# Cross-attention scores as 64-row matmuls, one per head, and the routed metadata copy on another engine

## The chip, the cores and the metric

The kernel runs on one NeuronCore of a Trainium2 chip. The metric is the device time of one execution in microseconds (us). TensorE multiplies matrices, VectorE (DVE), ScalarE (ACT) and GpSimd (POOL) work on elements, and SyncE (SP) issues most of the transfers. Data lies in SBUF and PSUM, each with 128 partitions; a matmul writes to a bank of PSUM.

## What is computed

A transformer layer on 16 sequences of 100 tokens, 256 channels: a cross-attention with 16 heads of 64 over a context of 361 tokens, then a feed-forward layer with one shared expert and seven routed experts, of which each token takes one.

```
h   = layernorm(x)
q   = h @ Wq                    # [16, 100, 16 heads, 64]
k,v = ctx @ Wkv                 # [16, 361, 16 heads, 64]
p   = softmax(q @ k.T * 64**-0.5)
x   = x + (p @ v) @ Wproj + bproj
h   = layernorm(x)
shared = swiglu(h, sw1, sw2, sw3)
e, w   = top-1 expert and its probability of sigmoid(h @ router_w.T + bias)
routed = w * swiglu(h, ew1[e], ew2[e], ew3[e])
x   = x + (0.5 * shared + routed) / (0.5 + w)
```

## The kernel before

Everything is written out engine by engine, with semaphores between them, so each engine runs its own list in order.

**Attention.** The unit of work is a step: one sequence b and one pair g of heads (0 to 7), so 16 x 8 = 128 steps, numbered n. The steps run through `each_step`. Since K and Q of a pair are projected eight steps ahead of their use, and V one sequence ahead, TensorE has in every step n, in this order:

- scores of n (line 616), into two PSUM banks, one for each head;
- the values product of n-2 (line 631), head 0 into PSUM partitions 0 to 63 and head 1 into 64 to 127: each uses 64 of the array's columns (column-tiled). It is 6 calls, in fp32, which is two passes for each call, so 12 instructions;
- the output projection of n-3 (line 642) and the transposes of the probabilities of n-1 (line 650);
- in the last pair of a sequence (g = 7) the transposes of x (line 594), in the first (g = 0) the router product (line 600), in the six between a part of V (line 558);
- K and Q of n+8 into the one bank `ps_kq`: line 547 for K (5 matmuls), line 549 for Q (2 calls, 4 instructions). Ahead of it TensorE waits for `kq_lo_ready`, which DVE gives when it has taken the part before out of that bank.

**Precision.** Most products are split. A number is rounded to the format fp32r (hi) and the rest (lo) is kept, and lo*hi + hi*lo + hi*hi are summed. For the scores K is kept as `kT`: for each head 128 partitions, the first 64 with hi of its 64 dimensions, the last 64 with lo. Q is kept twice, in both halves. So one 128-row matmul makes q*(hi + lo), and two for each head, with q_lo and q_hi, make all four terms: 4 matmuls a step, each 362 columns wide.

The work between projection and scores for one pair: ACT (`kq_hi`) copies hi of K for each head (line 812, 2 instructions of 64 partitions) and Q for each head into both halves (line 817, 4 instructions); then it raises `kq_hi_ready`. It waits for `q_ready` before the copies of Q, as `q_raw` has two buffers. POOL (`split_q`, lines 453 and 455) makes q_hi and q_lo. DVE (`kq_lo`, line 1005) makes lo of K, 2 instructions, and raises `kq_lo_ready`. ACT's other work in a step is the two exponentials (line 847), o_hi (line 852), the copy of V (line 823) and in g = 7 the copies of transposed x (lines 836 and 837), for which the router product waits. The first eight pairs are made ahead of step 0, in four banks in turn (line 587).

**Feed-forward.** The shared expert runs in chunks of four sequences. Then come the routed tiles of 128 tokens, 15 here. In tile t TensorE transposes the tokens of t+1 (line 749), makes the up product of t (line 771), the down product of t-1 (line 782), and the transposes of the hidden values of t (line 790). ACT, in the same tile: the copies of transposed hidden values (lines 936 and 937), hi of the up weights of t+1 (line 917, 2 instructions), then silu (lines 955 and 956) when the up product of t is there. DVE and POOL each make half of lo of the up weights (lines 1245 and 518). DVE then copies the 128x2 metadata of the tile, `meta_in` to `meta` (line 1284), multiplies silu with the up product (lines 1286 and 1287), and finishes tile t-1 (lines 1264 to 1267), which POOL adds to the output by a scattered transfer (line 509).

Of the kernel before, what the change touches and what calls it, by code (L numbers as in the profile page):

```python
# [6 lines left out]
F32 = mybir.dt.float32  # L7
# [27 lines left out]
Q_AT = 384  # L35
# [49 lines left out]
def build(nc, x, ylay, wq, wkv, wproj, bproj, eye, router, rbias, experts, consts, out):  # L85
    xs_dram = nc.dram_tensor("xs_dram", (NTX * T, XW), F32, kind="Internal").ap()
    with ExitStack() as ctx:
# [50 lines left out]

        kT = sb("kT", [128, H, LKE], F32R)
        q_hi = sb("q_hi", [128, H, LQ], F32R)  # L140
        q_lo = sb("q_lo", [128, H, LQ], F32R)
        o_hi = sb("o_hi", [128, 2, LQ], F32R)
# [13 lines left out]
        x1T = sb("x1T", [128, CC, LQ])  # L156
        q_raw = sb("q_raw", [128, 2, 2, LQ])
        zeros = sb("zeros", [128, XW])
# [250 lines left out]
        def _(pool):  # L409
# [39 lines left out]
            def split_q(n1, g):  # L449

                pair = slice(2 * g, 2 * g + 2)
                pool.wait_ge(kq_hi_ready, n1)
                pool.tensor_tensor(q_hi[:, pair, :], q_raw[:, g % 2], one[:].unsqueeze(2).broadcast_to([128, 2, LQ]), ALU.mult).then_inc(q_hi_ready, 1)  # L453
                pool.wait_ge(q_hi_ready, n1)
                pool.tensor_tensor(q_lo[:, pair, :], q_raw[:, g % 2], q_hi[:, pair, :].bitcast(F32), ALU.subtract).then_inc(q_ready, 1)  # L455

# [84 lines left out]
        def _(pe):  # L541
# [61 lines left out]
            def step(it, u):  # L603
# [3 lines left out]
                if steps_left(it, u):  # L607

                    if past(n, 0):
                        pe.wait_ge(exp_done, n)  # L610
                    if not more or not past(n, 0):
                        pe.wait_ge(kq_lo_ready, n + 1)
                    pe.wait_ge(q_ready, n + 1)
                    for h in range(2):
                        for m, qq in enumerate((q_lo, q_hi)):
                            last = pe.matmul(ps_s[:LQ, h, 0:LKE], qq[:, 2 * g + h, :], kT[:, 2 * g + h, :], start=m == 0, stop=m == 1)  # L616
                    last.then_inc(scores_ready, 1)
# [178 lines left out]
        def _(act):  # L796
# [11 lines left out]
            def kq_hi(n1, g, acc=ps_kq):  # L808

                act.wait_ge(kq_in_psum, n1)  # L810
                for h in range(2):
                    act.activation(kT[0:64, 2 * g + h, :], acc[64 * h:64 * h + 64, 0:LKE], ACT.Copy)  # L812
                if not (isinstance(n1, int) and n1 < 3):
                    act.wait_ge(q_ready, n1 - 2)
                for h in range(2):
                    for half in range(2):
                        last = act.activation(q_raw[64 * half:64 * half + 64, g % 2, h, :], acc[64 * h:64 * h + 64, Q_AT:Q_AT + LQ], ACT.Copy, scale=SCALE)  # L817
                last.then_inc(kq_hi_ready, 1)

# [111 lines left out]
            def routed(t, par, last=False):  # L931
# [21 lines left out]
                if past(t, 0):  # L953
                    act.wait_ge(rh_ready, t)
                act.activation(silu[:, 0:IM], ps_flat[:, 0:IM], ACT.Silu)
                act.activation(silu[:, IM:I], ps_flat[:, 2 * IM:2 * IM + IR], ACT.Silu).then_inc(rsilu_ready, 1)
# [4 lines left out]
        def _(dve):  # L961
# [39 lines left out]
            def kq_lo(n1, g, acc=ps_kq):  # L1001

                dve.wait_ge(kq_hi_ready, n1)
                for h in range(2):
                    last = dve.tensor_tensor(kT[64:128, 2 * g + h, :], acc[64 * h:64 * h + 64, 0:LKE], kT[0:64, 2 * g + h, :].bitcast(F32), ALU.subtract)  # L1005
                last.then_inc(kq_lo_ready, 1)

# [261 lines left out]
            def routed(t, par, last=False):  # L1269
# [10 lines left out]

                dve.wait_ge(xsT_ready, t + 1)
                if past(t, 1):
                    dve.wait_ge(ry_ready, t - 1)
                dve.tensor_copy(meta[:, par, :], meta_in[:, par, :])
                dve.wait_ge(rsilu_ready, t + 1)
# [50 lines left out]
```

## Time and profile before

| | |
|---|---|
| three runs, median | 925.9 us (925.48 to 926.18) |
| the profiled execution, whole | 923.9 us |
| its span, first to last instruction | 922.1 us |
| mean granted TensorE clock | 0.975 of full speed |
| TensorE busy | 841.8 us (91%) |
| DVE, ACT, POOL busy | 609.5, 597.8, 516.6 us |
| setup, weights and first K, Q, V | 0 to 41 us |
| attention | 41 to about 666 us |
| shared expert, routing | to 774 us |
| routed tiles | 774 to 922 us |

TensorE's busy time counts overlapping matmuls by modelled ends, so 91% doesn't say that it runs at its limit; the starts of its instructions do. Where an engine waits, the profile names who released it.

### The profile page before, as it was taken

Reading aid. Unit: us, or ns where it says so; the run is one execution under the profiler, and the core shown is the slowest. Engines: PE = TensorE matmul, PEld = TensorE weight load, DVE = VectorE, ACT = ScalarE, POOL = GpSimd, SP = SyncE. Lnnn points to the kernel's source line nnn. Section 1 sums busy time; section 2 is a strip of 40 time slices with the busy share of each in tenths; the row PEclk is TensorE's granted clock in tenths of the full one; section 3 lists DMA queues with packets and bytes.
Section 4 is the critical chain, followed back from the end, with each engine's and each line's share of the span. In section 5 each row is a group of like instructions: output and inputs, shape, how many; then the busy total and the mean of one; then the engine's idle time right before and its main releaser. Section 6 shows DMA issues by size and latency. Waiting matters only on the chain.

```text
span 922.1 us, 18136 instructions
## 1 busy us (share of the span) xinstructions
PE 841.8 (91%) x6110; PEld 728.8 (79%) x6111; DVE 609.5 (66%) x1205; ACT 597.8 (65%) x1710; POOL 516.6 (56%) x544
## 2 busy tenths in 40 slices
PE   7699999999999999999999999997869997988884
PEld 5688888888888888888888888886658886767673
DVE  3487766667676667767677666766566454787772
ACT  3887777777777787777777877785322233445442
POOL 3676666667566666666666666553362511455553
PEclk9899999999999999999999999998879999999998
DMA  8900000000000000000000000000061203711111
GB/s 265 290 18 2 17 2 17 7 13 16 0 16 0 16 16 0 16 0 16 16 0 16 0 0 0 1 1 1 15 277 36 83 25 129 310 22 33 20 25 16
DMA packets 17440, 40.39 MB, mean 44 GB/s; under 512 B 2322, under 2 KB 13338, under 8 KB 16122
## 3 DMA queue, kind: packets, MB, share of 16 engines
q1 hardware_dynamic: 13664, 35.82, 11.6%
q0 software_dynamic: 3184, 3.30, 2.0%
q10 hardware_dynamic: 554, 0.78, 0.3%
q8 instruction: 21, 0.34, 0.2%
q14 instruction: 17, 0.14, 0.1%
HBM read 32.06 MB, written 8.16 MB: 44 GB/s over the span
## 4 chain that ended last, share of the span: by engine, by line
PE 70%; ACT 12%; DVE 9%; issue 5%; DMA 1%; POOL 1%; ACTq 0%; DVEq 0%; POOLq 0%
PE ps L558 12%; PE ps L547 12%; PE ps L631 7%; PE ps L616 7%; PE ps L650 6%; PE ps L549 6%; PE ps L642 5%; PE ps L698 5%; ACT q_raw L817 4%; PE ps L771 4%; ACT kT L812 3%; PE ps L728 3%; PE ps L782 2%; DVE kT L1005 2%; PE ps L790 1%
## 5 line engine op out<-in xcount | busy, mean ns | idle before, releaser
L468 POOL TENSOR_TENSOR probs<-probs,rinv 100x722 f32<-100x722 f32 x128 | 178.2, 1392 | 57.9 <-DVE rinv L1040 57.6
L812 ACT ACTIVATE kT<-ps 64x362 fp32r<-64x362 f32 x256 | 120.0, 469 | 92.9 <-PE ps L549 91.2
L1005 DVE TENSOR_TENSOR kT<-ps,kT 64x362 fp32r<-64x362 f32 x256 | 136.6, 533 | 64.1 <-ACT q_raw L817 62.2
L1035 DVE TENSOR_REDUCE nmax<-ps 100x2 f32<-100x722 f32 x128 | 116.0, 907 | 91.1 <-PE ps L616 91.1
L453 POOL TENSOR_TENSOR q_hi<-q_raw,one 128x200 fp32r<-128x200 f32 x128 | 66.8, 522 | 167.9 <-ACT q_raw L817 167.8
L847 ACT ACTIVATE probs<-ps,nmax 100x361 f32<-100x361 f32 x256 | 142.1, 563 | 22.5 <-DVE nmax L1035 19.8
L817 ACT ACTIVATE q_raw<-ps 64x100 f32<-64x100 f32 x512 | 127.3, 249 | 5.9
L1051 DVE COPY pT<-ps 121x600 f32<-121x600 f32 x128 | 100.1, 782 | 5.7 <-PE ps L650 2.0
L650 PE MATMUL ps<-ident,probs 100*121 100x100 f32 x768 | 102.0, 269 | 0.0
L616 PE MATMUL ps<-kT,q_lo 128*100 128x362 f32 x256 | 93.0, 363 | 5.9 <-ACT probs L847 5.7
L631 PEld LDWEIGHTS ps<-pT,v_sb 121*64 121x64 f32 x1536 | 70.7, 138 | 34.6 <-issue 30.3
L631 PE MATMUL ps<-pT,v_sb 121*64 121x100 f32 x1536 | 95.8, 260 | 2.2 <-DVE o_lo L1055 2.0
L650 PEld LDWEIGHTS ps<-ident,probs 100*121 100x121 f32 x768 | 95.0, 189 | 0.5 <-POOL probs L468 0.4
L518 POOL TENSOR_TENSOR w_up_lo<-w_ex,w_up_hi 128x1408 fp32r<-128x1408 f32 x16 | 52.4, 3278 | 74.1 <-ACT w_up_hi L917 36.6
L455 POOL TENSOR_TENSOR q_lo<-q_raw,q_hi 128x200 fp32r<-128x200 f32 x128 | 78.9, 616 | 10.0
L616 PE MATMUL ps<-kT,q_hi 128*100 128x362 f32 x256 | 84.4, 330 | 0.0
L823 ACT ACTIVATE v_sb<-ps 121x512 f32<-121x512 f32 x96 | 57.6, 600 | 32.3 <-PE ps L558 32.3
L549 PE MATMUL ps<-xnT,wq_sb 128*128 (+1 forms) x512 | 75.1, 269 | 0.0
L549 PEld LDWEIGHTS ps<-xnT,wq_sb 128*128 128x128 f32 x512 | 74.2, 191 | 0.0
L547 PE MATMUL ps<-ya_hi,w_lo 128*128 128x362 f32 x128 | 45.8, 357 | 15.4 <-DVE kT L1005 14.5
L847 ACT ACTIVATION_READ_ACCUMULATOR probs<-ps,nmax 100x1 f32 x256 | 51.1, 200 | 0.0
L558 PE MATMUL ps<-w_hi,ya_lo 128*121 128x512 f32 x96 | 45.6, 475 | 4.1 <-POOL yb_hl L428 4.1
(167 smaller groups left out, 1944.7 us busy)
## 6 DMA issues: line engine op xcount, KB each, us to landing
w_ex<-experts SPq DMA_DIRECT2D x7, 2176.0 KB, 12.7
y_raw<-ylay SPq DMA_DIRECT2D x15, 364.0 KB, 3.1
xs_dram<-zeros SPq DMA_DIRECT2D x1, 2838.0 KB, 21.5
w_sh<-experts SPq DMA_DIRECT2D x1, 2176.0 KB, 12.7
xs<-xs_dram SPq DMA_DIRECT2D x16, 129.0 KB, 2.2
w_sh<-wkv SPq DMA_DIRECT2D x2, 1024.0 KB, 7.3
out<-x_sb SPq DMA_DIRECT2D x4, 400.0 KB
x_sb<-x SPq DMA_DIRECT2D x3, 400.0 KB
```

The source lines that it names most:

```text
L468: pool.tensor_tensor(probs[:, buf, :, 0:LKV], probs[:, buf, :, 0:LKV], rinv[:, buf, :].unsqueeze(2).broadcast_to([LQ, 2, LKV]), ALU.mult). ...
L547: pe.matmul(acc[:, 0:LKE], w[:, 0, a, cols], y[:, par, 0:LKE], start=i == 0, stop=i == 4)
L549: last = pe.matmul(acc[:, Q_AT:Q_AT + LQ], wq_sb[:, k, cols], xnT[:, k, bass.ds(b * LQ, LQ)], start=k == 0, stop=k == CC - 1)
L558: last = pe.matmul(acc[:KT, :], y[:, par, rows], w[:, 1, a, cols], start=m == 0, stop=m == 4)
L616: last = pe.matmul(ps_s[:LQ, h, 0:LKE], qq[:, 2 * g + h, :], kT[:, 2 * g + h, :], start=m == 0, stop=m == 1)
L631: last = pe.matmul(ps_o[64 * h:64 * h + 64, 0:LQ], v_sb[:, pv, j, cols], pT[:, buf, j, h, :], start=j == 0, stop=j == NKT - 1)
L650: last = pe.transpose(ps_t[:KT, h, j * LQ:(j + 1) * LQ], probs[:, 1 - buf, h, j * KT:(j + 1) * KT], ident[:LQ, :LQ])
L812: act.activation(kT[0:64, 2 * g + h, :], acc[64 * h:64 * h + 64, 0:LKE], ACT.Copy)
L817: last = act.activation(q_raw[64 * half:64 * half + 64, g % 2, h, :], acc[64 * h:64 * h + 64, Q_AT:Q_AT + LQ], ACT.Copy, scale=SCALE)
L847: last = act.activation(probs[:, buf, h, 0:LKV], ps_s[:LQ, h, 0:LKV], ACT.Exp, bias=nmax[:, buf, h:h + 1], scale=1.0, accum_out=rsum[:, bu ...
L1005: last = dve.tensor_tensor(kT[64:128, 2 * g + h, :], acc[64 * h:64 * h + 64, 0:LKE], kT[0:64, 2 * g + h, :].bitcast(F32), ALU.subtract)
L1035: dve.tensor_reduce(nmax[:, buf, :], ps_s[:LQ, :, 0:LKV], AX.X, ALU.max, negate=True).then_inc(nmax_ready, 1)
```

## The change

The layout of K and Q for the scores is the one in which the projection leaves them: head 0 of the pair in partitions 0 to 63, head 1 in 64 to 127. hi and lo of K are two tiles, `kT_hi` and `kT_lo`. The scores become three terms (lo*hi, hi*lo, hi*hi) of 64 rows for each head, so 6 matmuls of 64x100 weights and 362 columns, in pairs that use the upper and the lower half of the array's rows and write to two banks (row-tiled). ACT's part of a pair is 2 instructions, DVE's 1, POOL's two are half as wide. The term lo*lo is dropped. `between` only fills the room that is left. In a routed tile the copy of the metadata goes from DVE to ACT, just ahead of silu, with its two waits.

```diff
@@ -136,9 +136,11 @@
-        kT = sb("kT", [128, H, LKE], F32R)
-        q_hi = sb("q_hi", [128, H, LQ], F32R)
-        q_lo = sb("q_lo", [128, H, LQ], F32R)
+        kT_hi = sb("kT_hi", [128, PAIRS, LKE], F32R)
+        kT_lo = sb("kT_lo", [128, PAIRS, LKE], F32R)
+        q_hi = sb("q_hi", [128, PAIRS, LQ], F32R)
+        q_lo = sb("q_lo", [128, PAIRS, LQ], F32R)
+        sb("between", [128, 2 * PAIRS * LQ])
@@ -154,7 +156,7 @@
-        q_raw = sb("q_raw", [128, 2, 2, LQ])
+        q_raw = sb("q_raw", [128, 2, LQ])
@@ -448,11 +450,10 @@
-                pair = slice(2 * g, 2 * g + 2)
                 pool.wait_ge(kq_hi_ready, n1)
-                pool.tensor_tensor(q_hi[:, pair, :], q_raw[:, g % 2], one[:].unsqueeze(2).broadcast_to([128, 2, LQ]), ALU.mult).then_inc(q_hi_ready, 1)
+                pool.tensor_tensor(q_hi[:, g, :], q_raw[:, g % 2], one[:].broadcast_to([128, LQ]), ALU.mult).then_inc(q_hi_ready, 1)
                 pool.wait_ge(q_hi_ready, n1)
-                pool.tensor_tensor(q_lo[:, pair, :], q_raw[:, g % 2], q_hi[:, pair, :].bitcast(F32), ALU.subtract).then_inc(q_ready, 1)
+                pool.tensor_tensor(q_lo[:, g, :], q_raw[:, g % 2], q_hi[:, g, :].bitcast(F32), ALU.subtract).then_inc(q_ready, 1)
@@ -611,9 +612,10 @@
-                    for h in range(2):
-                        for m, qq in enumerate((q_lo, q_hi)):
-                            last = pe.matmul(ps_s[:LQ, h, 0:LKE], qq[:, 2 * g + h, :], kT[:, 2 * g + h, :], start=m == 0, stop=m == 1)
+                    for m, (qq, kk) in enumerate(((q_lo, kT_hi), (q_hi, kT_lo), (q_hi, kT_hi))):
+                        for h in range(2):
+                            rows = slice(64 * h, 64 * h + 64)
+                            last = pe.matmul(ps_s[:LQ, h, 0:LKE], qq[rows, g, :], kk[rows, g, :], start=m == 0, stop=m == 2)
@@ -808,14 +810,10 @@
-                for h in range(2):
-                    act.activation(kT[0:64, 2 * g + h, :], acc[64 * h:64 * h + 64, 0:LKE], ACT.Copy)
+                act.activation(kT_hi[:, g, :], acc[:, 0:LKE], ACT.Copy)
                 if not (isinstance(n1, int) and n1 < 3):
                     act.wait_ge(q_ready, n1 - 2)
-                for h in range(2):
-                    for half in range(2):
-                        last = act.activation(q_raw[64 * half:64 * half + 64, g % 2, h, :], acc[64 * h:64 * h + 64, Q_AT:Q_AT + LQ], ACT.Copy, scale=SCALE)
-                last.then_inc(kq_hi_ready, 1)
+                act.activation(q_raw[:, g % 2, :], acc[:, Q_AT:Q_AT + LQ], ACT.Copy, scale=SCALE).then_inc(kq_hi_ready, 1)
@@ -952,6 +950,10 @@
                     act.wait_ge(rh_ready, t)
+                act.wait_ge(xsT_ready, t + 1)
+                if past(t, 1):
+                    act.wait_ge(ry_ready, t - 1)
+                act.activation(meta[:, par, :], meta_in[:, par, :], ACT.Copy)
                 act.activation(silu[:, 0:IM], ps_flat[:, 0:IM], ACT.Silu)
@@ -1001,9 +1003,7 @@
-                for h in range(2):
-                    last = dve.tensor_tensor(kT[64:128, 2 * g + h, :], acc[64 * h:64 * h + 64, 0:LKE], kT[0:64, 2 * g + h, :].bitcast(F32), ALU.subtract)
-                last.then_inc(kq_lo_ready, 1)
+                dve.tensor_tensor(kT_lo[:, g, :], acc[:, 0:LKE], kT_hi[:, g, :].bitcast(F32), ALU.subtract).then_inc(kq_lo_ready, 1)
@@ -1278,10 +1278,6 @@
-                dve.wait_ge(xsT_ready, t + 1)
-                if past(t, 1):
-                    dve.wait_ge(ry_ready, t - 1)
-                dve.tensor_copy(meta[:, par, :], meta_in[:, par, :])
                 dve.wait_ge(rsilu_ready, t + 1)
```

## Rows read from the trace of the kernel before

**Rows 1.** the page, part 4: shares of the chain of the span by engine
```profile
PE 70%; ACT 12%; DVE 9%; issue 5%; DMA 1%; POOL 1%; ACTq 0%; DVEq 0%; POOLq 0%
```

**Rows 2.** the chain of work by line, 400 to 420 us (start us, us, what)
```profile
by line: PE ps L558 23.6%; PE ps L547 16.5%; PE ps L616 15.8%; PE ps L631 13.3%; PE ps L650 12.3%; PE ps L642 10.6%; PE ps L549 8.4%
...
409.72 0.67 PE ps L616 x4
```

**Rows 3.** the waits, 60 to 640 us (us in total, times, longest us)
```profile
PEld ps L547 <- DVE kT L1005: 9.0, 15, 0.7
PEld ps L600 <- ACT xnT L837: 8.0, 14, 0.6
...
PE ps L547 <- DVE kT L1005: 6.9, 16, 0.8
PE ps L600 <- ACT xnT L837: 5.7, 14, 0.4
```

**Rows 4.** the timeline of TensorE, 20 to 42 us: first projection matmul of a pair
```profile
22.44 0.40 PE L547 MATMUL ps<-ya_hi,w_lo 128*128 128x362 f32 x1 [0.75 <-ACT xnT L828]
...
23.70 0.41 PE L547 MATMUL ps<-ya_hi,w_lo 128*128 128x362 f32 x1
...
41.31 0.64 PE L547 MATMUL ps<-ya_hi,w_lo 128*128 128x362 f32 x1 [5.97 <-DVE kT L1005]
```

**Rows 5.** the windows, 43 to 44 us (after the engines: PEclk, DMA share, GB/s)
```profile
43.00:44.00 1.00, 1.00 (x6) 1.00 (x5) 0.17 (x1) 0.34 (x2) 0.39 (x1) 0.50 0.57 225
```

**Rows 6.** groups of instructions by line, whole span: xcount | busy us, mean ns
```profile
L1284 DVE COPY meta<-meta_in 128x2 f32<-128x2 f32 x15 | 35.1, 2340 | 1.1 <-issue 1.1
```

**Rows 7.** the timeline of all engines, 868 to 899 us
```profile
886.45 3.33 POOL L518 TENSOR_TENSOR w_up_lo<-w_ex,w_up_hi 128x1408 fp32r<-128x1408 f32 x1 [1.77 <-ACT w_up_hi L917]
886.52 2.95 PE L782 MATMUL ps<-w_ex,hT 128*128 x12
886.67 3.13 DVE L1284 COPY meta<-meta_in 128x2 f32<-128x2 f32 x1
...
890.71 0.88 PE L790 MATMUL ps<-ident,hT 128*128 128x128 f32 x6 [1.24 <-DVE hT L1287]
...
895.63 0.16 DVE L1284 COPY meta<-meta_in 128x2 f32<-128x2 f32 x1
...
898.36 0.87 PE L790 MATMUL ps<-ident,hT 128*128 128x128 f32 x6
```

**Rows 8.** the page, part 5: busy us, mean ns | idle us before, releaser
```profile
L812 ACT ACTIVATE kT<-ps 64x362 fp32r<-64x362 f32 x256 | 120.0, 469 | 92.9 <-PE ps L549 91.2
L1005 DVE TENSOR_TENSOR kT<-ps,kT 64x362 fp32r<-64x362 f32 x256 | 136.6, 533 | 64.1 <-ACT q_raw L817 62.2
...
L817 ACT ACTIVATE q_raw<-ps 64x100 f32<-64x100 f32 x512 | 127.3, 249 | 5.9
```

**Rows 9.** line 350, the loads of y_raw: from issue to landing
```profile
DMA to landing us min/median/max: 2.9/3.1/21.4
```

**Rows 10.** the timeline of TensorE, 409.4 to 411.4 us (start us, us, what, xcount)
```profile
409.73 0.33 PE L616 MATMUL ps<-kT,q_hi 128*100 128x362 f32 x1
...
410.07 0.32 PE L616 MATMUL ps<-kT,q_hi 128*100 128x362 f32 x1
410.32 0.74 PE L631 MATMUL ps<-pT,v_sb 121*64 121x100 f32 x12
410.99 0.36 PE L642 MATMUL ps<-wp_hi,o_lo 128*100 128x256 f32 x1
411.19 0.28 PE L642 MATMUL ps<-wp_lo,o_hi 128*100 128x256 f32 x1
411.31 0.28 PE L642 MATMUL ps<-wp_hi,o_hi 128*100 128x256 f32 x1
```

**Rows 11.** the timeline of TensorE, up to 410.47 and up to 410.64 us
```profile
410.32 0.39 PE L631 MATMUL ps<-pT,v_sb 121*64 121x100 f32 x4
...
410.32 0.56 PE L631 MATMUL ps<-pT,v_sb 121*64 121x100 f32 x8
```

## The prediction

> **What bounds the kernel now.** I read the chain of work that ended last first, by engine, to see whether there is one bound: TensorE holds 70% of it, ACT 12% and DVE 9% [rows 1]. These are averages over stages, so I read the chain stage by stage. In the middle of the attention it is TensorE alone: every share of 400 to 420 us is a PE line [rows 2]. There, time taken from ACT, DVE or POOL is worth nothing, and each step costs what TensorE's own instructions cost; the scores (line 616) are 0.67 us of it [rows 2].
>
> Next I asked when TensorE waits within the steady stretch (60 to 640 us). Two waits are left, each about once in a sequence [rows 3]: line 547 waits for DVE to take K out of the one projection bank, and line 600 for ACT's copy of x. Both are in the steps without a V part (g = 7 and g = 0), where TensorE has too little other work to cover ACT and DVE.
>
> At the start TensorE projects a pair in 1.26 us (22.44 to 23.70), but reaches its first projection within the steps only at 41.31, having waited 5.97 us for DVE's last K [rows 4]. In between the chain alternates ACT's copies of K and Q. The pause costs a second time: the granted clock of the window 43 to 44 us is 0.50, 1.2 GHz in place of 2.4, after those idle us [rows 5].
>
> In the routed tiles a copy of 128x2 numbers on DVE (line 1284) has a mean of 2.34 us, 15 times [rows 6]. The timeline shows why: POOL's split runs 886.45 to 889.78, the copy starts just after it and ends with it (3.13 us, to 889.80), and the multiplication (line 1286) is queued behind it. One tile further, where POOL started late, the same copy took 0.16 us [rows 7]. 35.1 us in all are 11 copies of 3.13 and 4 of 0.16. TensorE waits 1.24 us for this, ahead of line 790 [rows 7].
>
> The Trainium skill (SBUF — State Buffer, Who interferes with whom) says that GpSimd and DVE share a port pair, taken for a whole instruction, and that a copy from SBUF to SBUF on DVE can be one that needs it. The trace agrees: 3.13 us beside POOL, 0.16 without.
>
> **Part 1, fewer copies between projection and scores.** For a pair ACT drops one of two K copies (0.469 us) and three of four Q copies (0.249 each), together 1.22 us of 1.93; DVE drops one of two subtractions (0.533) [rows 8]. I take one instruction on 128 partitions to cost what it costs on 64, since all its columns are the same. POOL's two are half as wide; at worst they gain nothing. In the steady steps all that is covered by TensorE. It pays in two places.
>
> Start: TensorE's bound becomes 22.44 + 8 x 1.26 = 32.5 us for the eighth projection; then one K copy, one Q copy and one subtraction, 0.47 + 0.25 + 0.53 and some 0.2 of hand-over, give 34.0 in place of 41.31: 7.3 us. The next three steps, cold and with ACT on the chain today, give more: each is short of 1.2 us of ACT's work, and TensorE keeps its clock. I put 2 on that. Against it stands POOL: it asks for the third sequence's context earlier, and the longest of those loads took 21.4 us to land [rows 9]; ahead of 45 us it can't have it. That hides a part, so I take 0.8 back. Together -8.5; between -6 (POOL becomes the chain) and -10.
>
> Ends of sequences: the waits ahead of line 547 are 6.9 us on the matmul queue and 9.0 on the weight loads, those ahead of line 600 are 5.7 and 8.0 [rows 3]. K's chain gets shorter by 1.22 and 0.53 us and ACT's copy of x comes 1.2 earlier, while the longest single waits are 0.8 and 0.6, so all go. What is late next is TensorE itself. Worth between 12.6 and 17.0; I take -14.
>
> **Part 2, scores by rows.** Four matmuls of 128 rows become six of 64 in three pairs. Spacing today is (410.07 - 409.73) / 2 = 0.17 us [rows 10]. Nothing in the trace is row-tiled; the nearest is the values product, column-tiled: from 4 instructions to 8 the busy stretch grows from 0.39 to 0.56 us, 0.085 for each two [rows 11]. If its halves took turns, each would stream its 100 columns in 0.043 us. But line 782, fp32 in two passes as well and not tiled, takes 2.95 / 12 = 0.25 us for an instruction of 256 columns [rows 7], so 0.10 for 100. Two halves run side by side, then, and their weight loads too. I take the same for rows: three pairs at 0.17 = 0.51 us.
>
> Then the change of shape. Today each step goes to column tiles and back. Going in, the gap from the last scores matmul is 0.25 and not 0.17 (+0.08); the 12 instructions take 410.99 - 410.32 = 0.67 where six pairs at 0.085 are 0.51 (+0.16); coming back, the first gap of line 642 is 0.20 and not 0.12 (+0.08) [rows 10, 11]. That is 0.32 for two switches, 0.16 each. After the change a step has three: 128 rows to row tiles, to column tiles, and back. So the scores cost 0.51 + 0.16 = 0.67, as before: zero. With 120 steps that project, the ends are a free switch, -0.16 x 120 = -19, and one that costs double, +19.
>
> The Trainium skill (TensorEngine Tiling (Array Packing), Key Properties) speaks against this part: "Changing tiling mode (not just tile) drains the TensorE". By the same page row tiles work in parallel. The first is what the gaps above show; the second no row here shows.
>
> **Part 3, the metadata copy.** DVE's list loses it, so the multiplication can start when silu is done. The tile without the stall gives the price: line 790 came at 890.71 and again at 898.36, 7.65 us apart, while a stalled tile shows 1.24 us of waiting in its place [rows 7], which makes 8.9. The 11 stalled tiles give 11 x 1.3 = 14.3 us; what is next is TensorE's own work of a tile. ACT gets one small copy ahead of silu, 0.16 to 0.25 us by the smallest rows [rows 7, 8]. Its two waits are for things long done by then (TensorE had to have the first, and the second is two tiles old), and silu, which is queued behind it, has some 0.9 us to spare, since the down product runs meanwhile; only in the first tile it is on the path. So -14; nothing if another DVE instruction runs into POOL's split instead.
>
> **Sum.** -8.5 - 14 + 0 - 14 = -36.5 us. The profiled execution took 923.9 us, so 887.4; the median of the plain runs, 925.9, lies 2.0 above it. I predict 888.
>
> **Rivals.** (1) The row halves take turns. For it: no row shows a pair of row tiles, and both halves of a pair write to the same partitions, in two banks; against it: the column halves run together. Each pair then costs one more matmul, 3 x 0.17 = 0.51 us a step, 120 x 0.51 = +61: 949, slower than before. It decides from 36.5 / 120 = 0.30 us a step, so once the second of a pair starts over 0.10 us after the first. (2) The third kind of switch costs 0.32 and not 0.16, or loads of the two halves aren't covered: 907. For it: Q's weights are 100 columns wide, against 64 in the values product. (3) The new switch costs nothing, as the first loads for the upper rows overlap with line 549's last matmul: 869. Against it: neither of the two switches of today is free [rows 10]. (4) The stall moves: the end of DVE's tile (lines 1264 and 1267, both reading SBUF) meets POOL's split, and part 3 gives nothing: 902. Against it: in the undisturbed tile POOL was done in time.
>
> **How the numbers follow.** Forecast 0.50, rival 1 0.15, rival 2 0.15, rival 3 0.12, rival 4 0.08. The range leaves out rival 1 and reaches from rival 3 with a little of part 1's ends (867) past rivals 2 and 4 to 912. A measurement can tell about 0.2% (1.9 us) from no change. Rival 1 alone ends slower: 0.15; nearly nothing lies within 0.2%: 0.01; the rest, 0.84, is faster.
>
> **What would show it.** Right: the chain at 400 to 420 us is all PE, with about 0.67 us for line 616 and starts of its six matmuls in twos; no waits for line 1005 and for the copy of x in 60 to 640 us; line 547 of the steps begins near 34 us at full granted clock; distances of line 790 of 7.65 us. Wrong: six evenly spaced scores matmuls, a long gap ahead of the first, or another long DVE row beside POOL's split.

## The result and the profile after

The changed kernel takes 884.4 us (median of 884.17, 884.33, 884.44 and 887.24) against 926.0 us before: a ratio of 0.9554, with a 95% interval of 0.953 to 0.958. The profiled execution took 884.17 us, 1.9 us more than its span.

The page's first part and the engines' line of its fourth part, of the changed kernel:

```profile
span 882.3 us, 18009 instructions
...
PE 833.8 (95%) x6366; PEld 714.7 (81%) x6367; DVE 487.1 (55%) x1062; ACT 430.9 (49%) x1213; POOL 466.4 (53%) x544
...
PE 83%; DVE 6%; DMA 3%; SPq 2%; ACT 2%; issue 1%; POOL 1%; POOLq 0%; DVEq 0%
```

TensorE's share of the chain went from 70 to 83% and ACT's from 12 to 2% [rows 1]. The page's fifth part has the instructions that answer to [rows 8]:

```profile
L813 ACT ACTIVATE kT_hi<-ps 128x362 fp32r<-128x362 f32 x128 | 60.7, 474 | 95.4 <-PE ps L550 95.4
...
L1006 DVE TENSOR_TENSOR kT_lo<-ps,kT_hi 128x362 fp32r<-128x362 f32 x128 | 67.3, 526 | 8.8 <-ACT q_raw L816 8.8
L454 POOL TENSOR_TENSOR q_hi<-q_raw,one 128x100 fp32r<-128x100 f32 x128 | 45.1, 352 | 43.3 <-ACT q_raw L816 40.8
```

On 128 partitions an instruction costs what it cost on 64 (474 ns against 469, 526 against 533), and there is half the number. The chain by line, 400 to 420 us:

```profile
by line: PE ps L548 17.2%; PE ps L618 16.7%; PE ps L633 16.6%; PE ps L644 12.6%; PE ps L652 12.3%; PE ps L559 11.8%; PE ps L550 10.1%; PE ps L595 1.7%; PE ps L601 1.4%
...
409.26 0.67 PE ps L618 x6
```

All of it is TensorE, as in [rows 2], and the scores (now line 618) cost the same 0.67 us with six matmuls as with four. TensorE's timeline inside one such block:

```profile
405.10 0.41 PE L618 MATMUL ps<-kT_hi,q_lo 64*100 64x362 f32 x2
405.35 0.32 PE L618 MATMUL ps<-kT_lo,q_hi 64*100 64x362 f32 x2
405.51 0.32 PE L618 MATMUL ps<-kT_hi,q_hi 64*100 64x362 f32 x2
405.77 0.74 PE L633 MATMUL ps<-pT,v_sb 121*64 121x100 f32 x12
```

Each row stands for two matmuls, one per head. The last two pairs begin 0.16 us apart, one matmul's pace [rows 10]; from the first pair to the second it is 0.25, and from the last to the values product 0.26. The two of a pair begin 4 ns apart: the halves run side by side.

The waits, 50 to 615 us (us in total, times, longest us). These are the only ones of TensorE over 0.4 us in all; those of [rows 3] are gone. PE is TensorE's queue of matmuls, PEld that of its weight loads:

```profile
PEld ps L633 <- issue: 29.5, 117, 0.3
PEld ps L618 <- ACT probs L845: 3.2, 4, 2.1
PE ps L618 <- ACT probs L845: 2.4, 3, 1.9
PEld ps L633 <- DVE pT L1051: 2.2, 4, 0.7
```

At the start, TensorE's and POOL's timelines, 33 to 50 us:

```profile
34.06 0.40 PE L548 MATMUL ps<-ya_hi,w_lo 128*128 128x362 f32 x1 [0.69 <-DVE kT_lo L1006]
...
48.88 0.88 PE L652 MATMUL ps<-ident,probs 100*121 100x100 f32 x6 [1.45 <-POOL probs L469]
```
```profile
44.87 1.82 POOL L422 TENSOR_TENSOR ya_hi<-y_raw,one 128x364 fp32r<-128x364 f32 x1 [4.27 <-DMA y_raw<-ylay]
```

The first projection of the steps comes at 34.06 in place of 41.31 [rows 4], and the windows 20 to 33 and 33 to 45 us are granted 1.00 where one of before showed 0.50 [rows 5]. The 4.27 us that POOL waits for the third context are the reserve that the prediction had kept for [rows 9].

In the routed tiles, the timelines of ACT and of TensorE, 786 to 798 us:

```profile
794.39 0.20 ACT L956 ACTIVATE meta<-meta_in 128x2 f32<-128x2 f32 x1 [0.46 <-PE ps L773]
```
```profile
789.42 0.87 PE L792 MATMUL ps<-ident,hT 128*128 128x128 f32 x6
...
797.07 0.88 PE L792 MATMUL ps<-ident,hT 128*128 128x128 f32 x6
```

The copy takes 0.20 us on ACT, while POOL's split runs (794.13 to 797.46), and the tiles are 7.65 us apart with no wait ahead of the transposes [rows 7].

To place the 39.8 us of the span I took milestones from TensorE's timelines: the first transposes (line 650, now 652) of the probabilities of the eighth, the 119th and the last step, then the first transposes (line 790, now 792) of the first and of the last routed tile.

| stretch | before, us | after, us | difference | predicted |
|---|---|---|---|---|
| start to the eighth step | 81.05 | 72.53 | -8.5 | -8.5 |
| to the 119th step (13 steps g = 7, 14 steps g = 0) | 539.35 | 522.48 | -16.9 | -14, scores 0 |
| to the last step | 40.15 | 37.40 | -2.8 | in the terms above |
| to the first routed tile | 120.01 | 122.87 | +2.9 | 0 |
| to the last routed tile | 125.99 | 111.29 | -14.7 | -14 |
| to the end | 15.6 | 15.7 | +0.2 | 0 |

Between the eighth and the 119th step, only two steps of eight changed: the distance of g = 7 went from 4.716 to 4.101 us and that of g = 0 from 4.769 to 4.116; the other six are 4.88 to 4.91 in both kernels. The first row holds the end g = 7 of the first sequence (4.72 to 3.92 us), and the third the last end (4.72 and 4.44 us, now 3.93 and 3.44).

### The profile page after: what moved, and what is told of

Its sections match the earlier page's. It is cut to its first block, busy times and chain, and to the rows that moved or that the text cites. A ratio compares the mean times of both kernels' runs of the same rounds, so it can differ in the third digit from the quotient of the medians.

```text
span 882.3 us, 18009 instructions
## 1 busy us (share of the span) xinstructions
PE 833.8 (95%) x6366; PEld 714.7 (81%) x6367; DVE 487.1 (55%) x1062; ACT 430.9 (49%) x1213; POOL 466.4 (53%) x544
## 4 chain that ended last, share of the span: by engine, by line
PE 83%; DVE 6%; DMA 3%; SPq 2%; ACT 2%; issue 1%; POOL 1%; POOLq 0%; DVEq 0%
PE ps L559 12%; PE ps L548 11%; PE ps L633 9%; PE ps L618 9%; PE ps L652 8%; PE ps L644 7%; PE ps L773 6%; PE ps L550 6%; PE ps L700 5%; PE ps L784 4%; PE ps L730 3%; DMA y_raw<-ylay 2%; ACT probs L845 1%; PE ps L792 1%; SPq L335 1%
## 5 line engine op out<-in xcount | busy, mean ns | idle before, releaser
L813 ACT ACTIVATE kT_hi<-ps 128x362 fp32r<-128x362 f32 x128 | 60.7, 474 | 95.4 <-PE ps L550 95.4
L633 PEld LDWEIGHTS ps<-pT,v_sb 121*64 121x64 f32 x1536 | 70.7, 138 | 36.5 <-issue 30.5
L1051 DVE COPY pT<-ps 121x600 f32<-121x600 f32 x128 | 98.1, 767 | 3.0 <-PE ps L652 2.7
L821 ACT ACTIVATE v_sb<-ps 121x512 f32<-121x512 f32 x96 | 57.6, 600 | 70.6 <-PE ps L559 70.6
L1040 DVE RECIPROCAL rinv<-rsum 100x2 f32<-100x2 f32 x128 | 21.2, 166 | 108.7 <-ACT probs L845 108.7
L1006 DVE TENSOR_TENSOR kT_lo<-ps,kT_hi 128x362 fp32r<-128x362 f32 x128 | 67.3, 526 | 8.8 <-ACT q_raw L816 8.8
L454 POOL TENSOR_TENSOR q_hi<-q_raw,one 128x100 fp32r<-128x100 f32 x128 | 45.1, 352 | 43.3 <-ACT q_raw L816 40.8
L618 PE MATMUL ps<-kT_hi,q_lo 64*100 64x362 f32 x256 | 52.9, 410 | 4.4 <-ACT probs L845 4.2
L456 POOL TENSOR_TENSOR q_lo<-q_raw,q_hi 128x100 fp32r<-128x100 f32 x128 | 50.8, 397 | 10.0
L644 PE MATMUL ps<-wp_hi,o_lo 128*100 128x256 f32 x128 | 47.1, 368 | 0.1
```

The lines of the kernel that those rows point to most:

```text
L618: last = pe.matmul(ps_s[:LQ, h, 0:LKE], qq[rows, g, :], kk[rows, g, :], start=m == 0, stop=m == 2)
L633: last = pe.matmul(ps_o[64 * h:64 * h + 64, 0:LQ], v_sb[:, pv, j, cols], pT[:, buf, j, h, :], start=j == 0, stop=j == NKT - 1)
L644: last = pe.matmul(ps_y[:LQ, 0:C], o[:, 1 - buf, :], w[:, go, :], start=go == 0 and i == 0, stop=go == PAIRS - 1 and i == 2)
L1006: dve.tensor_tensor(kT_lo[:, g, :], acc[:, 0:LKE], kT_hi[:, g, :].bitcast(F32), ALU.subtract).then_inc(kq_lo_ready, 1)
L1051: dve.tensor_copy(pT[:, 1 - buf, :, :, :].rearrange("p j h q -> p h j q"), ps_t[:KT, :, 0:NKT * LQ].rearrange("p h (j q) -> p h j q", j=NK ...
```

## Experiments

The distances between steps decide most of them, so they stand in one table: when the eighth step's transposes begin, the mean distance of the steps g = 7, g = 0 and g = 3 in the 13 sequences of the middle, and when the last step's begin, all by the same milestone as above, with the median of the runs.

| kernel | eighth step | g = 7 | g = 0 | g = 3 | last step | median, us |
|---|---|---|---|---|---|---|
| before | 81.05 | 4.716 | 4.769 | 4.902 | 660.54 | 926 |
| changed | 72.53 | 4.101 | 4.116 | 4.901 | 632.41 | 884.4 |
| metadata copy alone | 80.58 | 4.715 | 4.760 | 4.902 | 659.66 | 911.6 |
| layout alone | 72.23 | 4.101 | 4.116 | 4.901 | 634.52 | 897.3 |
| one more switch | 73.75 | 4.574 | 4.613 | 5.076 | 671.12 | 923.0 |
| one row half | 74.50 | 4.589 | 4.587 | 5.389 | 694.80 | 955.2 |
| ACT's copies back | 78.73 | 4.101 | 4.276 | 4.901 | 641.56 | 893.6 |
| DVE's subtraction back | 72.68 | 4.101 | 4.118 | 4.901 | 632.85 | 886.3 |
| copies behind the signal | 78.21 | 4.101 | 4.411 | 4.901 | 642.98 | 895.1 |
| both back | 78.38 | 4.247 | 4.281 | 4.901 | 645.69 | 893.7 |
| copies by halves | 82.65 | 4.722 | 4.772 | 4.901 | 662.74 | 912.6 |

### The two parts alone

**The metadata copy alone**, in the kernel before:

```diff
+                act.wait_ge(xsT_ready, t + 1)
+                if past(t, 1):
+                    act.wait_ge(ry_ready, t - 1)
+                act.activation(meta[:, par, :], meta_in[:, par, :], ACT.Copy)
...
-                dve.tensor_copy(meta[:, par, :], meta_in[:, par, :])
```

> The kernel before with only the metadata copy moved to ACT, scores and layout as they were. My theory: DVE's copy was held up beside POOL's split in 11 tiles, 1.3 us each, so this alone gives 14 to 15 us (about 911 by the runs of before at 926), the routed tiles come 7.65 us apart, and nothing else moves. Rival: the tiles got faster because something else came earlier in the changed kernel (weights, tokens in HBM); then this alone gives under 5 us.

Measured: 911.6 us, ratio 0.984 (0.981 to 0.987), so -14.3. **The layout alone** is the changed kernel with that copy back on DVE:

> The changed kernel with the metadata copy back on DVE. My theory: the parts add up, so it takes the changed kernel's 884.4 plus 14 to 15 us, about 899, with routed tiles 8.9 us apart again, and the attention as in the changed kernel. Rival: with ACT's and DVE's other load gone the copy no longer meets POOL's split; then it stays near 884.

Measured: 897.3 us, ratio 0.968 (0.965 to 0.971), so -28.6. The group of that copy in this kernel, 765 to 880 us:

```profile
L1280 DVE COPY meta<-meta_in 128x2 f32<-128x2 f32 x14 | 38.0, 2711 | 0.0
```

The stall of [rows 6] is there again and the attention is that of the changed kernel. The two gains, 14.3 and 28.6, make 42.9, the 41.7 us of the change within their intervals (2.7 and 3.0 us either way): no effect of the parts on each other can be told.

### What the row halves do

**Head by head**: the same six matmuls, all of head 0 ahead of all of head 1. I thought that two neighbours in the queue have to lie on different halves.

```diff
-                    for m, (qq, kk) in enumerate(((q_lo, kT_hi), (q_hi, kT_lo), (q_hi, kT_hi))):
-                        for h in range(2):
+                    for h in range(2):
+                        for m, (qq, kk) in enumerate(((q_lo, kT_hi), (q_hi, kT_lo), (q_hi, kT_hi))):
```

> The changed kernel with the same six scores matmuls in another order: three of head 0 (upper rows), then three of head 1 (lower rows). My theory: two matmuls run side by side only when they stand next to each other in different row halves; in this order at most the third and the fourth do. So 5 to 6 lengths of 0.17 us in place of 3: 0.34 to 0.51 us a step, 120 steps, 41 to 61 us more: 925 to 945. Rival: what the scores cost is set by weight loads or by the switches of shape and not by the pairs, so the order doesn't matter: 884 to 890.

Measured: 885.7 us, ratio 0.957 (0.954 to 0.960). The expectation missed. TensorE's timeline of one block:

```profile
405.69 0.41 PE L618 MATMUL ps<-kT_hi,q_lo 64*100 64x362 f32 x2
405.93 0.33 PE L618 MATMUL ps<-kT_lo,q_hi 64*100 64x362 f32 x2
406.09 0.33 PE L618 MATMUL ps<-kT_hi,q_hi 64*100 64x362 f32 x2
```

The first row holds the first and the fourth matmul issued, head 0's and head 1's first. The fourth begins 10 ns after the first, ahead of the second and the third: each half has a stream of its own, and the issue order between heads didn't matter. The Trainium skill (TensorE: Matmul & The Clock Gate, The mechanism) says that matmuls start and end strictly in the order of the program; the rows of this block show another order across row halves, so here the measurement decides.

**One row half** gives both heads the lower 64 rows, the direct test of rival 1:

```diff
-                            rows = slice(64 * h, 64 * h + 64)
-                            last = pe.matmul(ps_s[:LQ, h, 0:LKE], qq[rows, g, :], kk[rows, g, :], start=m == 0, stop=m == 2)
+                            last = pe.matmul(ps_s[:LQ, h, 0:LKE], qq[0:64, g, :], kk[0:64, g, :], start=m == 0, stop=m == 2)
```

> The changed kernel, with the matmuls of both heads on the lower 64 rows of the array: head 1 gets the scores of head 0, so its part of the output is another one. Same count, same shape, same number of switches; only the row half of three of the six matmuls differs. My theory (the halves work side by side, and six matmuls cost three): the scores cost 0.5 us more per step, 120 steps, so about +60 us, 945 us, with some of it hidden where TensorE waited anyway. The rival (the six matmuls are bound by what comes after the array, or take turns already): no change, 884 us.

Measured: 955.2 us, ratio 1.031 (1.028 to 1.034). Its timeline:

```profile
404.19 0.57 PE L617 MATMUL ps<-kT_hi,q_lo 64*100 64x362 f32 x2
404.60 0.49 PE L617 MATMUL ps<-kT_lo,q_hi 64*100 64x362 f32 x2
404.93 0.49 PE L617 MATMUL ps<-kT_hi,q_hi 64*100 64x362 f32 x2
405.35 0.73 PE L632 MATMUL ps<-pT,v_sb 121*64 121x100 f32 x12
```

The block takes 1.16 us and not 0.67, and every step is 0.47 to 0.50 longer. That is what side by side is worth. Of the 70.6 us of its span, 54.1 lie between the eighth and the 119th step, 2.0 ahead of them and 6.3 between the 119th and the last. Another 8.2 come after the last step and are no cost of the layout: with other scores the tokens go to other experts, and there are 16 routed tiles in place of 15.

**Four matmuls** leaves out head 1's two corrections:

```diff
                         for h in range(2):
+                            if h == 1 and m < 2:
+                                continue
...
```

> The changed kernel, with head 1's scores made of the product of the high halves alone (its two correction terms are left out), so four matmuls in place of six: three on one row half and one on the other. My theory (each row half has its own stream, the longer one sets the time): the scores cost the same 0.67 us, 884 us. The rival (the matmuls share something and take turns): a third of 0.5 us less per step, 120 steps, 20 us less, 864 us.

Measured: 886.4 us, ratio 0.957 (0.954 to 0.960), as my theory had it. Its timeline:

```profile
404.62 0.40 PE L620 MATMUL ps<-kT_hi,q_lo 64*100 64x362 f32 x1
404.63 0.40 PE L620 MATMUL ps<-kT_hi,q_hi 64*100 64x362 f32 x1
404.87 0.32 PE L620 MATMUL ps<-kT_lo,q_hi 64*100 64x362 f32 x1
405.03 0.32 PE L620 MATMUL ps<-kT_hi,q_hi 64*100 64x362 f32 x1
405.28 0.31 PE L635 MATMUL ps<-pT,v_sb 121*64 121x100 f32 x2
```

The longer stream sets the time, three matmuls on one half; the other half is idle for free.

### What a switch of shape costs

**One more switch** puts the values product between the first pair of the scores and the other two, which makes four changes of shape a step in place of three:

```diff
-                    for m, (qq, kk) in enumerate(((q_lo, kT_hi), (q_hi, kT_lo), (q_hi, kT_hi))):
...
+                    scores(g, 0, 1)
...
+                if steps_left(it, u):
+                    scores(g, 1, 3).then_inc(scores_ready, 1)
```

> The changed kernel with the scores in two parts: the first pair, then the values product of two steps before (column-tiled), then the other two pairs. The same matmuls, but four changes of shape a step in place of three. My theory: a change costs 0.16 us, 120 steps, so 19 us more, about 903. Rival: a change is nearly free and the 0.67 us of the scores are three pairs at 0.22 us each; then it stays within 5 us of 884.

Measured: 923.0 us, ratio 0.996 (0.994 to 0.998), twice the loss expected. The ordinary step grew from 4.901 to 5.076 us: 0.175, the switch (0.16 was worked out). But g = 7 and g = 0 grew by 0.47 and 0.50. The timeline shows why these pay more:

```profile
403.90 0.41 PE L610 MATMUL ps<-kT_hi,q_lo 64*100 64x362 f32 x2
404.24 0.73 PE L638 MATMUL ps<-pT,v_sb 121*64 121x100 f32 x12
404.91 0.41 PE L610 MATMUL ps<-kT_lo,q_hi 64*100 64x362 f32 x2
405.15 0.33 PE L610 MATMUL ps<-kT_hi,q_hi 64*100 64x362 f32 x2
```

The scores end 0.8 us later in the step, and maximum, exponential and normalization are behind them. In the steps with a V part that is covered; that it is this chain which isn't in the two short ones I only argue. These steps account for 28.3 us between the eighth and the 119th step. Another 9.2 lie between the 119th and the last step, at a mean granted clock of 0.65 where the changed kernel has 0.81; what lowered it no run tells.

### Which engine's work was late at the ends of the sequences

The changed kernel took work from ACT, DVE and POOL. I gave it back in parts, with TensorE's program untouched. **ACT's copies back**, into a tile that nothing reads:

```diff
...
+                at = LKE * (g % 4)
+                act.activation(between[0:64, at:at + LKE], acc[0:64, 0:LKE], ACT.Copy)
+                for i in range(3):
+                    act.activation(between[64:128, at + 100 * i:at + 100 * i + LQ], acc[0:64, Q_AT:Q_AT + LQ], ACT.Copy, scale=SCALE)
                 act.activation(q_raw[:, g % 2, :], acc[:, Q_AT:Q_AT + LQ], ACT.Copy, scale=SCALE).then_inc(kq_hi_ready, 1)
```

> The changed kernel, with ScalarE given back the four copies per sequence that the change took from it (one of K, three of Q), written into a tile that nothing reads. TensorE's program is that of the changed kernel. My theory: ScalarE's shorter queue at the ends of the sequences is what made the next sequence's first projection blocks and the first step earlier, so most of the 8.5 us at the start and of the 17 us at the sequence ends come back: 905 to 909 us. The rival: VectorE's shorter work, or something else, did it, and the copies hide beside TensorE as before: 885 to 890 us. Between them, both engines' queues carry a part.

Measured: 893.6 us, ratio 0.965 (0.962 to 0.968), between the 905 of the theory and the 890 of the rival. The start lost 6.2 us of its gain, but g = 7 nothing and g = 0 0.16. **DVE's subtraction back**:

```diff
...
+                dve.tensor_tensor(between[0:64, LKE * (g % 4):LKE * (g % 4) + LKE], acc[0:64, 0:LKE], kT_hi[0:64, g, :].bitcast(F32), ALU.subtract)
                 dve.tensor_tensor(kT_lo[:, g, :], acc[:, 0:LKE], kT_hi[:, g, :].bitcast(F32), ALU.subtract).then_inc(kq_lo_ready, 1)
```

> The changed kernel, with VectorE given back the subtraction per sequence that the change took from it, written into a tile that nothing reads. My theory (ScalarE's queue was the late one): 0 to 5 us more, 885 to 890 us. The rival, that the waits on kT at the heads of the sequences were VectorE's own lateness: at one subtraction of 0.5 us and one more wait for it per sequence, and up to the whole gain of 17 us at the sequence ends, 893 to 902 us.

Measured: 886.3 us, ratio 0.956 (0.952 to 0.960), and no step moved. Neither alone brings back the ends, so **both back**, the two diffs together:

> The changed kernel, with both given back at once: ScalarE's four copies per block of K and Q, and VectorE's subtraction, all ahead of the signal that frees the PSUM bank, as they stood before the change. Given back alone, the copies cost 9.2 us and the subtraction 1.9 us, which is 11 of the 25 us that the change gained at the start and at the ends of the sequences. My theory: they stand in series (six copies, then two subtractions, then TensorE may write the bank), each end has a slack that either one alone mostly fits into, and together they overrun it: 14 ends x 1.25 us come back and the start's 8.5 us, so 907 to 912 us, the time of the kernel with the metadata copy alone. The rival: the two prices add up and the rest of the gain is in TensorE's new layout or in GpSimd's halved splits: 893 to 898 us.

Measured: 893.7 us, ratio 0.964 (0.961 to 0.967). By its time the rival had it and my theory had fallen. But g = 7 had begun to move for the first time, to 4.247. **The copies behind the signal** load ACT as much but stand after it has released DVE and POOL:

```diff
...
                 act.activation(q_raw[:, g % 2, :], acc[:, Q_AT:Q_AT + LQ], ACT.Copy, scale=SCALE).then_inc(kq_hi_ready, 1)
+                if not (isinstance(n1, int) and n1 < 3):
+                    at, old = LKE * (g % 4), (g - 2) % PAIRS
+                    act.activation(between[0:64, at:at + LKE], kT_hi[0:64, old, :].bitcast(F32), ACT.Copy)
+                    for i in range(3):
+                        act.activation(between[64:128, at + 100 * i:at + 100 * i + LQ], kT_hi[0:64, old, 0:LQ].bitcast(F32), ACT.Copy, scale=SCALE)
```

> The changed kernel, with ScalarE given four copies of the same sizes per block of K and Q, but behind the signal to VectorE and GpSimd and from SBUF (older K), so that they load ScalarE but don't stand between the block and its bank. (The first two blocks of the program go without.) If the place in the chain counts: 884 to 887 us, less than with the copies ahead of the signal (893.6). If ScalarE's load as such counts, since its exponentials come later: 893 us or more.

Measured: 895.1 us, ratio 0.966 (0.963 to 0.970). ACT's load counts by itself: at the start, where ACT is on the chain, and at g = 0, whose wait for x is for ACT (4.411). It leaves g = 7 alone, whose wait is for the bank.

What was left was to compare the stand-ins with the copies that they stood for. ACT's timeline of one block with both back:

```profile
384.46 0.47 ACT L813 ACTIVATE kT_hi<-ps 128x362 fp32r<-128x362 f32 x1 [0.74 <-PE ps L550]
384.83 0.45 ACT L817 ACTIVATE between<-ps 64x362 f32<-64x362 f32 x1
385.30 0.52 ACT L819 ACTIVATE between<-ps 64x100 f32<-64x100 f32 x3
385.83 0.25 ACT L820 ACTIVATE q_raw<-ps 128x100 f32<-128x100 f32 x1
```

Here copies overlap: the second begins 0.37 us after the first though one takes 0.47, and three small ones take 0.52 together though one takes 0.24. In the kernel before, two copies of K take 0.95 and four of Q 1.03 (its timeline of ACT, 351 to 354 us). All copies in these rows fit one rule: a copy overlaps with the one ahead if source and target begin at the same partitions as its own, and waits for its end if either begins at another one. The copies of before alternated, my stand-ins mostly didn't. **Copies by halves** restores the rows. The first block (`-` and `+`) is K's, the second Q's, the third DVE's subtraction:

```diff
-                act.activation(kT_hi[:, g, :], acc[:, 0:LKE], ACT.Copy)
+                for h in range(2):
+                    rows = slice(64 * h, 64 * h + 64)
+                    act.activation(kT_hi[rows, g, :], acc[rows, 0:LKE], ACT.Copy)
...
-                act.activation(q_raw[:, g % 2, :], acc[:, Q_AT:Q_AT + LQ], ACT.Copy, scale=SCALE).then_inc(kq_hi_ready, 1)
...
+                act.activation(q_raw[0:64, g % 2, :], acc[0:64, Q_AT:Q_AT + LQ], ACT.Copy, scale=SCALE)
+                act.activation(between[64:128, at:at + LQ], acc[0:64, Q_AT:Q_AT + LQ], ACT.Copy, scale=SCALE)
+                act.activation(between[0:64, at:at + LQ], acc[64:128, Q_AT:Q_AT + LQ], ACT.Copy, scale=SCALE)
+                act.activation(q_raw[64:128, g % 2, :], acc[64:128, Q_AT:Q_AT + LQ], ACT.Copy, scale=SCALE).then_inc(kq_hi_ready, 1)
...
-                dve.tensor_tensor(kT_lo[:, g, :], acc[:, 0:LKE], kT_hi[:, g, :].bitcast(F32), ALU.subtract).then_inc(kq_lo_ready, 1)
+                for h in range(2):
+                    rows = slice(64 * h, 64 * h + 64)
+                    last = dve.tensor_tensor(kT_lo[rows, g, :], acc[rows, 0:LKE], kT_hi[rows, g, :].bitcast(F32), ALU.subtract)
+                last.then_inc(kq_lo_ready, 1)
```

> The changed kernel with ScalarE's and VectorE's work in the instructions of before: K copied in two pieces of 64 rows, Q in four (two of them into a tile that nothing reads), with source and target on the rows that they had before, and K's low part made by two subtractions of 64 rows. TensorE's program and GpSimd's are those of the changed kernel. In the kernel that gave both engines stand-ins with other rows (893.7), ScalarE's six copies began 0.37, 0.46, 0.15, 0.13 and 0.25 us after each other, where before they began 0.48 and 0.26 us apart; the chain from the block's end to the freed bank was 2.6 us there and 3.1 us before, and the step behind it 4.25 against 4.72 us. My theory: with the rows of before the copies no longer overlap, the chain is 3.0 to 3.1 us again, each of the 14 ends costs 1.2 us, and the time is that of the kernel with the metadata copy alone, 905 to 912 us. The rival: half of the gain lies in TensorE's layout or in GpSimd's halved splits, and the time stays at 893 to 898 us.

Measured: 912.6 us, ratio 0.988 (0.985 to 0.991): the time of the kernel with the metadata copy alone, to 1 us. ACT's and DVE's timelines of a block, and its waits at 50 to 615 us:

```profile
382.57 0.94 ACT L815 ACTIVATE kT_hi<-ps 64x362 fp32r<-64x362 f32 x2 [0.65 <-PE ps L550]
383.52 0.25 ACT L819 ACTIVATE q_raw<-ps 64x100 f32<-64x100 f32 x1
383.78 0.24 ACT L820 ACTIVATE between<-ps 64x100 f32<-64x100 f32 x1
384.04 0.25 ACT L821 ACTIVATE between<-ps 64x100 f32<-64x100 f32 x1
```
```profile
384.58 1.08 DVE L1014 TENSOR_TENSOR kT_lo<-ps,kT_hi 64x362 fp32r<-64x362 f32 x2 [0.43 <-ACT q_raw L822]
```
```profile
PEld ps L548 <- DVE kT_lo L1014: 8.5, 15, 0.7
PEld ps L601 <- ACT xnT L841: 7.5, 13, 0.6
```

From ACT's first copy to the freed bank it is 384.58 + 1.08 - 382.57 = 3.09 us, where both back had 2.63 (384.46 to 387.09, by the same two timelines). The chain grew by 0.46 and g = 7 by 4.722 - 4.247 = 0.475. The step pays for the chain one to one once it is over some 2.5 us: the 0.15 us by which both back exceeds 4.101, taken from its 2.63. The means of this chain over the blocks between the eighth and the 119th step agree: 3.10 us before, with the metadata copy alone and by halves, 2.62 with both back, and 2.46 (DVE's subtraction back), 2.19 (ACT's copies back) and 2.02 (changed, and copies behind the signal) in the kernels whose g = 7 stays at 4.101. That is the mechanism of g = 7: a series of ACT and DVE with a slack, in which each part alone fits. At g = 0 the wait is for ACT's copy of x: ACT's load moves it (4.276 and 4.411), DVE's subtraction alone doesn't (4.118). TensorE's new layout and POOL's shorter splits bring nothing by themselves: both are in this kernel, and all of the gain is gone. Whether the whole gain would come with POOL's splits at their old width no run tells.

The two parts of the chain don't simply add, as DVE's list has the maximum of the scores ahead of the subtraction. ACT's and DVE's timelines of one block of the changed kernel, 385 to 388 and 385 to 389 us:

```profile
386.00 0.25 ACT L816 ACTIVATE q_raw<-ps 128x100 f32<-128x100 f32 x1
```
```profile
386.30 0.91 DVE L1035 TENSOR_REDUCE nmax<-ps 100x2 f32<-100x722 f32 x1 [1.39 <-PE ps L618]
387.12 0.53 DVE L1006 TENSOR_TENSOR kT_lo<-ps,kT_hi 128x362 fp32r<-128x362 f32 x1
```

ACT is done at 386.25, but the subtraction stands behind the maximum, which waits for TensorE's scores. So part of what ACT is given back hides there: its copies back lengthen the chain by 0.17 us only.

### A version that might be better

**The third sequence's context first.** SyncE issues that load ahead of the shared expert's weights and the zero fill, for the waits of 4.27 and 1.45 us above.

```diff
...
+            load_y(2, 0)
             sp.wait_ge(w_split, 3)
             sp.dma_start(w_sh[:], experts[0]).then_inc(ld_wsh, 16)
...
+            load_y(3, 1)
+            with sp.Fori(2, B // 2) as it:
```

> The changed kernel, with the load of the third sequence's context issued ahead of the shared expert's weights and of the zero fill on SyncE's queue, where it stood behind them. In the changed kernel GpSimd waits 4.27 us for that load at 44.87 us and TensorE 1.45 us for GpSimd's work at 48.88 us. If that wait is worth what TensorE's row says: 1.5 us less, 883 us. If something else is late right behind it, or the weights then come too late: 884 to 888 us.

Measured: 885.2 us (882.7 to 886.8), ratio 0.955 (0.953 to 0.958): no gain that can be told. In its trace both waits are gone, and from the first step's transposes to the eighth's it takes 33.1 us where the changed kernel takes 34.8. But the first step came at 39.02 in place of 37.69. That lateness is older than the edit: TensorE's matmuls of the first V block fell from 0.43 us apart to 0.23 at 18.6 us and not at 17.2, the clock going from its lower level to the upper one, and the first changed load was issued at 20.75. The head-by-head kernel has the old order of loads and its fall at 18.25, so a late start too: its first step came at 38.96, and it takes 33.7 us to the eighth. Beside it the edit is worth 0.6 us and not 1.7. What it is worth after an early rise isn't settled; its five times vary by 4.1 us. No version beat the changed kernel.

## Why the prediction was right

888 was predicted, 884.4 measured, inside the range; and in the profiled execution -39.8 us where the sum had -36.5. The sum's 887.4 is for the profiled execution; with the 2.0 us by which the median lies above it, it comes to 889.4 and not 888. By its steps:

- **What bounds the kernel.** Right. Nothing of what ACT, DVE and POOL were spared shows in the six covered steps of a sequence: 4.90 us before and after.
- **Start, -8.5.** -8.5 measured, but that the two agree so well is in part luck. The first projection of the steps came at 34.06 for 34.0, and the first transposes 7.4 us earlier, as predicted (7.3). The next three steps, which had 2 - 0.8 = 1.2 us in the sum, gave 0.4: the reserve for the third context was a real wait, 1.45 us on TensorE. The other 0.8 us are the first sequence's end, which belongs to the next term. The reason held: with the copies by halves, the eighth step comes at 82.65 (before: 81.05).
- **Ends of sequences, -14.** The mechanism was right, the size wasn't: -16.9 to the 119th step. The prediction had 12.6 to 17.0 as ends, the waits on the matmul queue and those on the weight loads [rows 3], and took a value between. With the first sequence's g = 7 (0.8) and the last end (1.8), which lie outside that stretch, the ends gave some 19.5 us, more than the prediction's upper figure. The steps g = 7 and g = 0 of the middle became 0.615 and 0.653 us shorter. The weight loads' waits come to 9.0 / 15 = 0.60 and 8.0 / 14 = 0.57 an end, the matmuls' to 0.43 and 0.41. So the longer row, that of the weight loads, is the nearer price here.
- **Its reason, which was too simple.** Each of the two savings was thought to add (1.22 and 0.53). The runs show a series with a slack: one alone, given back, costs the ends 2 us or nothing, and only the whole of it brings the waits of before back. From ACT's first copy to the freed bank the change saved 3.10 - 2.02 = 1.08 us and not 1.75. ACT's 1.22 us was itself too low, as the two copies that remain overlap (they begin 0.37 us apart, not 0.48), but behind them DVE's maximum of the scores now ends last.
- **Scores, 0.** Right in each term: pairs 0.16 us apart (0.17 was taken), the third switch 0.175 by experiment (0.16), side by side shown by the run on one half. Rival 1 was priced at 0.51 us a step; it costs 0.49. Rivals 2 and 3 are out by the 0.67 us of the block.
- **Metadata copy, -14.** -14.7 in the trace, of which the 11 distances that had the stall make 14.3, and -14.3 alone. 7.62 to 7.65 us between tiles, as read from the one tile without a stall; rival 4, a new stall, didn't come.
- **Not foreseen: -2.8 and +2.9.** Of the -2.8, 1.8 are the last sequence's end, which the layout alone shows too; the rest and the +2.9 go with the clock. Two windows of before (first fence) and two of after (second), the second of each beginning with the last step's transposes (behind the engines: PEclk, DMA share, GB/s):

```profile
650.50:660.50 10.00, 8.80 (x65) 7.27 (x64) 5.38 (x14) 4.26 (x14) 5.01 (x5) 0.66 0.01 2
660.50:670.50 10.00, 7.36 (x54) 6.41 (x52) 5.61 (x13) 2.97 (x5) 3.09 (x3) 1.00 0.34 114
```
```profile
622.40:632.40 10.00, 6.82 (x71) 5.53 (x72) 6.69 (x15) 4.61 (x17) 5.41 (x5) 0.96 0.00 1
632.40:642.40 10.00, 9.88 (x53) 8.90 (x52) 3.01 (x10) 2.13 (x4) 0.51 (x1) 0.70 0.14 29
```

Before, the last 10 us of the steps had a mean of 0.66 of the upper level (2.4 GHz), and the shared expert's first matmuls all of it; now the steps' end has 0.96 and the stretch behind it 0.70. The pairs of line 698, now 700, begin 0.37 us apart before and 0.67 after. The runs don't tie this to the change. With the metadata copy alone, whose attention is that of before, the stage from the last step to the first routed tile takes 122.8 us too, at a mean granted clock of 0.921 (before: 120.0 at 0.943; changed: 122.9 at 0.920). With the layout alone it takes 121.7, and the last steps behind the end take 32.4 us where the changed kernel has 30.0, at the same program in the attention. What sets when the clock falls there no run tells.

## What to carry to other kernels

Where an engine waits for a chain of two others, measure the chain's whole length against its cover: here savings on it were worth nothing below the cover and full price above, so what one part is worth alone tells little of the sum. For the price of a wait of TensorE, the row of the weight loads came nearest here (0.60 and 0.57 us for 0.615 and 0.653). And before a stand-in is read as "this work costs nothing", compare its spacing in the trace with that of the work that it stands for.

## What the runs showed of the chip

- Row halves of TensorE (64 rows, 100 columns of weights, 362 of data, fp32r) run side by side, first starts 3 to 10 ns apart, whatever the order between the halves; six matmuls on one half take 1.16 us as a block, on two halves 0.67.
- A change of the array's shape costs 0.16 to 0.175 us.
- ACT's copies out of PSUM begin 0.37 us after one another at 0.47 us each (362 columns), and 0.13 to 0.15 at 0.24 (100 columns), where first source and target partitions stay the same; 0.48 and 0.26 where one of them changes. The small copies compare best: 64x100 elements in both kernels, on the same partitions three times over with both back, on alternating ones by halves. DVE's subtractions do the same: 0.45 us apart (384 to 388 us with both back), 0.54 by halves (1.08 for two).
